# Attention, gate and expert kernel on eight cores: the key weights' quarters ahead of the first tokens in the DMA queue, and both prepared in turn

## The chip, the cores and the metric

The kernel runs on the eight cores of one Trainium2 chip. The metric is the time of one execution on the device, that of the slowest core, in microseconds (us). Engines are called PE (TensorE), DVE (VectorE), ACT (ScalarE), POOL (GpSimd) and SP (SyncE, which here only issues DMAs).

## The reference, cut to what matters

2048 tokens of width 512, 32 heads of 16. The change touches only the first steps: layer norm, and the projection of the tokens on the key weights.

```python
xn = (x - mean(x)) / sqrt(var(x) + 1e-5)
q, k, v = (xn @ Wq.T), (xn @ Wk.T), (xn @ Wv.T)      # (2048, 32 heads, 16)
q, k = rope(q), rope(k)
# chunks of 64 keys: each query's chunk attends to its own chunk and the 3 others
# with the largest q . mean(k); causal softmax inside them
o = softmax(where(allowed & causal, q @ k.T / 4, -1e30)) @ v
o = o * rsqrt(mean(o * o) + 1e-6) * o_norm_weight * sigmoid(xn @ Wg1.T @ Wg2.T)
out = x + o @ Wo.T + expert(xn)                      # one of 8 experts of rank 64
```

## The kernel before, in words

Every core projects all 2048 keys (in its own order of chunks) and 256 queries of its own, then runs attention over 32 heads. The keys are worked on in four blocks of 512 tokens; a block arrives twice, as rows (`x`, for the statistics of layer norm) and transposed (`xt`, for the projections), and 512 input channels are four quarters of 128, with the index k (`KT` is 4).

Layer norm is not applied to the keys. Instead the weights are centred: `weight_mean` on PE multiplies the raw weights by a matrix filled with 1/512, which gives the mean over all 512 channels in PSUM, and `centre(k)` on DVE subtracts it from quarter k. So the mean needs all four quarters, and no quarter can be centred ahead of it. The deviation is applied later, through the rotation tables (`fold`) and at V's copy.

The projection is done in about full float32 precision as three matmuls: a tile is cast to a high part (`token_high`, `weight_high` on ACT, into `xh` and `wh`) and the rest is its low part (`token_low`, `weight_low` on DVE, into `xl` and `wl`). `project_first(0)` on PE does the first projection quarter by quarter: for each k it waits for `wl_done` and `x_split` to count k + 1, and then issues six matmuls (two halves of the output, three products). Behind it PE takes the mean of the value weights, `weight_mean(1)`, which `centre_pair` on DVE waits for, and then the rest of the first block.

The order of the work is written out by hand: each engine has its own list of instructions, and semaphores join them. SP issues all DMAs, in the order of its list, into one queue. Ahead of the first mean PE does `keep_busy(WARM_UP)`, 16 matmuls of 128x128 on the constant matrix, whose result is never used. In the trace a matmul of plain float32 data (the warm-up and the means) has two records, and one of the split parts has one.

Names in the trace: `qstack<-xt` is the load of transposed tokens (their buffer shares the space of `qstack`), `vall<-wqkv` that of key or value weights (`raw` lies in `vall`), `maskq` holds the constant matrix. After the queries are transposed (`turn_queries`, which signals `tp_done`) SP goes on with the loads of the next block.

Of the kernel before, what the change touches and what calls it, by code (L numbers as in the profile page):

```python
# [20 lines left out]
KT = D // P  # L21
# [150 lines left out]
def build(nc, x, xt, xq, wqkv, wlr, wg2, wo, wa, wb, onorm, br, rope, ropeq, krows, cbias, fut, perm, identf, identb, tri,  # L172
# [7 lines left out]
    with ExitStack() as ctx:  # L180
# [3 lines left out]
        def sem(name):  # L184
            return ctx.enter_context(nc.semaphore(name))
# [38 lines left out]
        raw = vall[:, 0:2 * KT * D].rearrange("p (w k n) -> p w k n", w=2, k=KT)  # L224
# [104 lines left out]
        ld_wk = [sem(f"ld_wk{i}") for i in range(KT)]  # L329
# [149 lines left out]
        def _(sp):  # L479
# [10 lines left out]
                sp.dma_start(cs[:, n % 2], rope[:, :, n * BW:(n + 1) * BW]).then_inc(ld_rope[n % 2], 16)  # L490

            for k in range(KT):
                sp.dma_start(xt_sb[:, k, :], xt[:, k, 0:BW]).then_inc(ld_xt0[k], 16)
            for k in range(KT):
                sp.dma_start(raw[:, 0, k, :], wqkv[1, :, k, :]).then_inc(ld_wk[k], 16)
            sp.dma_start(raw[:, 1], wqkv[2]).then_inc(ld_wv, 16)
            load_x(0)
            sp.dma_start(idf[:], identf).then_inc(ld_id, 16)
# [536 lines left out]
        def _(act):  # L1035
# [4 lines left out]
            def token_high(b, k):  # L1040
                if b == 0:
                    act.wait_ge(ld_xt0[k], 16)
                else:
                    act.wait_ge(ld_xt, 16 * b)

                if b > 1 and k == 0:
                    act.wait_ge(v_done, 4 * (b - 1))
                nc.scalar.copy(xh[:, b % 2, k, :], xt_sb[:, k, :]).then_inc(xh_done, 1)  # L1048

            def weight_high(k):  # L1050
                act.wait_ge(w_centred, k + 1)
                nc.scalar.copy(wh[:, 0, k, :], raw[:, 0, k, :]).then_inc(wh_done, 1)
# [32 lines left out]
            nc.scalar.activation(mv[:, 0, 0:1], mean_sb[:, 0:1], ACT.Sqrt).then_inc(sqrt_loaded, 1)  # L1085
            for k in range(KT):
                token_high(0, k)
            for k in range(KT):
                weight_high(k)
            deviations(0)  # L1090
            for i in range(2):
# [171 lines left out]
        def _(dve):  # L1263
            def centre(k):
                dve.wait_ge(w_mean, 1)
                nc.vector.tensor_tensor(raw[:, 0, k, :], raw[:, 0, k, :], ps[:, W_MEAN[0], :], ALU.subtract).then_inc(w_centred, 1)
# [67 lines left out]
            def weight_low(k):  # L1334

                dve.wait_ge(wh_done, k + 1)
                nc.vector.tensor_tensor(wl[:, 0, k, :], raw[:, 0, k, :], wh[:, 0, k, :].bitcast(F32), ALU.subtract).then_inc(wl_done, 1)

            def token_low(b, k):
                n = KT * b + k  # L1340
                dve.wait_ge(xh_done, n + 1)
                nc.vector.tensor_tensor(xl[:, b % 2, k, :], xt_sb[:, k, :], xh[:, b % 2, k, :].bitcast(F32),  # L1342
                                        ALU.subtract).then_inc(x_split, 1)
# [27 lines left out]

            nc.vector.memset(mean_sb, 1.0 / D).then_inc(mean_set, 1)
            nc.vector.memset(tri_sb[:], 0.0).then_inc(tri_zero, 1)
            for k in range(KT):
                token_low(0, k)
            centre(0)
            for k in range(1, KT):
                centre(k)
                weight_low(k - 1)
            weight_low(KT - 1)  # L1380
            dve.wait_ge(sqrt_loaded, 1)
            statistics(0)
            inverse_deviations(0)
# [398 lines left out]
```

## Time and profile before

| | us |
|---|---|
| median of 3 runs | 314.95 (314.64 to 336.87) |
| the profiled execution, its own time | 315.73 |
| span of its slowest core (core 0) | 313.9 |
| spans of all cores | 305.0 to 313.9 |
| PE busy, share of the span | 288.2, 92% |
| DVE busy | 229.0, 73% |
| ACT busy | 180.2, 57% |
| POOL busy | 102.5, 33% |

The span is the time from the first to the last instruction of a core; the execution's own time has 1.8 us more around it. The busy shares are means over stages with different limits: the projections take about the first 140 us, and attention the rest. The page's granted clock of PE is given as a share of 2.4 GHz; it is 0.978 in the mean on core 0.

### The profile page before, as it was taken

What the parts mean: (1) busy time and instruction counts of PE and PEld (TensorE: products, weight loads), DVE (VectorE), ACT (ScalarE), POOL (GpSimd) and SP (SyncE); (2) the same over time, 40 slices, a digit from 0 to 9 for tenths busy, and PEclk for the clock granted to TensorE, in tenths of its full rate; (3) what the DMA queues carried; (4) which work ended last, traced back from release to release, by engine and by line L of the source; (5) the groups of instructions that cost most, each with busy time, mean ns of one, the idle gap of its engine ahead of it and who ended that gap; (6) DMA issues with size and microseconds to landing.
All of it is one profiled execution on the core that took longest, in us unless ns stands there. A gap on an engine that the chain in (4) does not pass through costs nothing.

```text
span 313.9 us, 8926 instructions; the slowest of 8 cores (305.0 to 313.9 us)
## 1 busy us (share of the span) xinstructions
PE 288.2 (92%) x3642; PEld 218.2 (70%) x3642; DVE 229.0 (73%) x660; ACT 180.2 (57%) x266; POOL 102.5 (33%) x84
## 2 busy tenths in 40 slices
PE   8679989999978999993996999999999999999975
PEld 8156768888667878792335777778767677778754
DVE  2194894971989746991279888888889988888453
ACT  4032427052334357450135898999888888889760
POOL 0000778368469964456017010010003040331020
PEclk9869999999999999998799999999999999999999
DMA  6993193999912956999803233343324332241001
GB/s 168 277 245 122 47 284 116 174 223 283 248 35 66 204 159 108 198 237 241 240 2 90 65 102 104 102 104 102 86 73 102 103 100 85 75 104 53 2 2 67
DMA packets 22376, 40.82 MB, mean 130 GB/s; under 512 B 4176, under 2 KB 12112, under 8 KB 21600
## 3 DMA queue, kind: packets, MB, share of 16 engines
q1 hardware_dynamic: 22336, 40.25, 50.4%
q8 instruction: 29, 0.48, 0.7%
q14 instruction: 11, 0.09, 0.1%
HBM read 32.64 MB, written 7.60 MB: 128 GB/s over the span
## 4 chain that ended last, share of the span: by engine, by line
PE 50%; DMA 17%; DVE 12%; SPq 7%; POOL 7%; issue 4%; ACT 2%; POOLq 0%; DVEq 0%
PE ps L774 11%; PE ps L818 11%; PE ps L804 8%; DMA qstack<-xt 6%; PE ps L794 4%; DMA k_parts<-arena 4%; PE ps L913 3%; DMA arena<-wb 3%; DMA vall<-wqkv 3%; POOL arena L465 3%; PE ps L748 3%; SPq L540 3%; PE ps L651 2%; DVE xl L1342 2%; POOL arena L455 2%
## 5 line engine op out<-in xcount | busy, mean ns | idle before, releaser
L1200 ACT ACTIVATE arena<-ps 128x1024 f32<-128x1024 f32 (+1 forms) x96 | 87.9, 918 | 15.1 <-PE ps L794 8.3
L774 PE MATMUL ps<-kstack,qstack 127*32 127x512 bf16 x640 | 80.2, 385 | 0.7
L1504 DVE TENSOR_REDUCE arena<-ps 128x1 f32<-128x512 f32 x96 | 63.9, 688 | 14.7 <-PE ps L774 14.6
L818 PE MATMUL ps<-arena,vall 128*17 128x256 f32 (+3 forms) x1024 | 64.4, 307 | 0.0
L1500 DVE CUSTOM_DVE_ANT_0 ps<-ps,tri_sb 128x512 f32<-128x512 f32 x64 | 44.0, 691 | 13.3 <-PE ps L774 13.3
L818 PEld LDWEIGHTS ps<-arena,vall 128*17 128x17 f32 x1024 | 42.3, 96 | 10.5 <-ACT arena L1200 0.4
L774 PEld LDWEIGHTS ps<-kstack,qstack 127*32 127x32 bf16 x640 | 24.0, 94 | 13.2 <-DVE arena L1504 4.8
L804 PE MATMUL ps<-qstack,kstack 128*128 128x128 bf16 (+3 forms) x384 | 30.8, 225 | 0.6 <-ACT arena L1200 0.6
L804 PEld LDWEIGHTS ps<-qstack,kstack 128*128 128x128 bf16 x384 | 24.5, 98 | 8.7 <-issue 7.5
L472 POOL TENSOR_SCALAR maskq<-arena 128x256 bf16<-128x256 f32 x7 | 7.5, 1068 | 65.8 <-DVE arena L1472 65.7
L1342 DVE TENSOR_TENSOR xl<-qstack,xh 128x512 fp32r<-128x512 f32 x16 | 15.0, 985 | 18.4 <-ACT xh L1048 18.4
L693 PE MATMUL ps<-wh,xh 128*128 128x512 f32 x64 | 25.8, 403 | 1.5 <-ACT vall L1069 1.1
L693 PE MATMUL ps<-wh,xl 128*128 128x512 f32 x64 | 25.0, 390 | 0.0
L693 PE MATMUL ps<-wl,xh 128*128 128x512 f32 x64 | 25.0, 390 | 0.0
L794 PE MATMUL ps<-qstack,kstack 128*32 128x256 bf16 x512 | 23.9, 272 | 0.0
L665 PE MATMUL ps<-xh,wh 128*128 128x512 f32 x56 | 22.6, 404 | 1.1 <-DVE kstack L1362 1.1
L1077 ACT CAST arena<-arena 128x1024 bf16<-128x1024 f32 x8 | 8.3, 1043 | 25.8 <-POOL arena L1621 25.8
L1173 ACT COPY qstack<-ps 32x512 bf16<-32x512 bf16 (+1 forms) x32 | 17.6, 551 | 9.1 <-PE ps L748 8.3
L1670 POOL TENSOR_TENSOR arena<-arena 128x256 f32<-128x256 f32 x8 | 4.9, 612 | 53.9 <-ACT arena L1219 53.9
L665 PE MATMUL ps<-xl,wh 128*128 128x512 f32 x56 | 21.8, 390 | 0.0
L665 PE MATMUL ps<-xh,wl 128*128 128x512 f32 x56 | 21.8, 389 | 0.0
L455 POOL TENSOR_TENSOR arena<-arena 128x1024 bf16<-128x1024 f32 (+1 forms) x9 | 17.9, 1986 | 8.5 <-ACT arena L1082 7.7
(176 smaller groups left out, 558.5 us busy)
## 6 DMA issues: line engine op xcount, KB each, us to landing
k_parts<-arena SPq DMA_DIRECT2D x16, 384.0 KB, 7.7
kstack<-k_parts SPq DMA_DIRECT2D x32, 192.0 KB, 3.2
qstack<-x SPq DMA_DIRECT2D x4, 1024.0 KB, 11.3
kstack<-k_parts SPq DMA_DIRECT2D x32, 128.0 KB, 3.1
qstack<-xt SPq DMA_DIRECT2D x3, 1024.0 KB, 17.3
arena<-rope SPq DMA_DIRECT2D x4, 512.0 KB, 15.1
kstack<-k_parts SPq DMA_DIRECT2D x32, 64.0 KB, 2.9
qstack<-xt SPq DMA_DIRECT2D x4, 256.0 KB, 4.4
```

The costliest lines, as they stand in the source:

```text
L455: ops.tensor_tensor(parts[:, v % 4, :, 2, 0:wd], rot[:, v % 4, :, 0:wd], parts[:, v % 4, :, 1, 0:wd], ALU.subtract).then_inc(lo_done, 1)
L665: mm = pe.matmul(pbank(u, half), a[:, 0, k, m * P:(m + 1) * P], b[:, n % 2, k, :], start=(k == 0 and a is wh and b is xh), stop=(k == KT - ...
L693: mm = pe.matmul(ps[:, V_BANKS[t % len(V_BANKS)], :], a[:, n % 2, k, at:at + P], b[:, 1, k, :], start=(k == 0 and a is xh and b is wh), st ...
L774: mm = pe.matmul(o, qstack[0:P - 1, h, q0:q0 + 32], kstack[0:P - 1, h % RING, key:key + BW], start=True, stop=True, tile_position=(0, at))
L794: mm = pe.matmul(dst[32 * r:32 * r + 32, at:at + q1 - q0], kstack[:, h % RING, k0:k0 + 32], qstack[:, h, q0:q1], start=True, stop=(j > 1), ...
L804: mm = pe.matmul(dst[:, at:at + q1 - q0], kstack[:, h % RING, j * P:(j + 1) * P], qstack[:, h, q0:q1], start=True, stop=(j > 1))
L818: mm = pe.matmul(PV[32 * r:32 * r + VW, q0:q1], v4[:, h, j, :], prob[:, i % PROBS, at:at + q1 - q0], start=(j in PV_FIRST), stop=(j in PV_ ...
L1173: nc.scalar.copy(qstack[KR:P, h:heads[-1] + 1:2, :], MISCB[KR:P, 0:NQ * len(heads)].rearrange("p (h c) -> p h c", c=NQ)).then_inc(misc_rea ...
L1200: nc.scalar.activation(prob[:, i % PROBS, 0:WIDTH[g]], s2_pair(i)[:, 0:WIDTH[g]], ACT.Exp, scale=float(HD) ** -0.5).then_inc(exp_done, 1)
L1342: nc.vector.tensor_tensor(xl[:, b % 2, k, :], xt_sb[:, k, :], xh[:, b % 2, k, :].bitcast(F32), ALU.subtract).then_inc(x_split, 1)
L1500: nc.vector.tensor_tensor_reduce(out=S1[i % 2], in0=S1[i % 2], in1=tri_sb[:], scale=1.0, scalar=-SENT, op0=ALU.add, op1=ALU.max, accum_out ...
L1504: nc.vector.tensor_reduce(mxp[:, h % 2, n:n + 1], S1[i % 2], AX.X, ALU.max).then_inc(s1_read, 1)
```

## The change

SP issues the four quarters of the key weights first and the four quarters of the first tokens second. ACT casts token quarter k and weight quarter k in turn. DVE centres and splits in turn too: it no longer does the four token quarters in a row at the start. PE, POOL and everything behind these steps keep their order.

```diff
@@ SP
             for k in range(KT):
+                sp.dma_start(raw[:, 0, k, :], wqkv[1, :, k, :]).then_inc(ld_wk[k], 16)
+            for k in range(KT):
                 sp.dma_start(xt_sb[:, k, :], xt[:, k, 0:BW]).then_inc(ld_xt0[k], 16)
-            for k in range(KT):
-                sp.dma_start(raw[:, 0, k, :], wqkv[1, :, k, :]).then_inc(ld_wk[k], 16)
             sp.dma_start(raw[:, 1], wqkv[2]).then_inc(ld_wv, 16)
             load_x(0)
@@ ACT
             for k in range(KT):
                 token_high(0, k)
-            for k in range(KT):
                 weight_high(k)
             deviations(0)
@@ DVE
+            centre(0)
             for k in range(KT):
                 token_low(0, k)
-            centre(0)
-            for k in range(1, KT):
-                centre(k)
-                weight_low(k - 1)
-            weight_low(KT - 1)
+                if k + 1 < KT:
+                    centre(k + 1)
+                weight_low(k)
             dve.wait_ge(sqrt_loaded, 1)
             statistics(0)
```

DVE before, from its two memsets to the statistics of x. `xl` is a token's low part, `wl` a weight's, and `vall<-vall,ps` is the centring of a quarter:

```order
L1373 MEMSET tri_sb 128x256
L1342 TENSOR_TENSOR xl<-qstack,xh 128x512 x4
L1266 TENSOR_TENSOR vall<-vall,ps 128x512 x2
L1337 TENSOR_TENSOR wl<-vall,wh 128x512
L1266 TENSOR_TENSOR vall<-vall,ps 128x512
L1337 TENSOR_TENSOR wl<-vall,wh 128x512
L1266 TENSOR_TENSOR vall<-vall,ps 128x512
L1337 TENSOR_TENSOR wl<-vall,wh 128x512 x2
L1276 BN_STATS arena<-qstack 128x6 x4
```

DVE after, the same place (line numbers are one lower):

```order
L1265 TENSOR_TENSOR vall<-vall,ps 128x512
L1341 TENSOR_TENSOR xl<-qstack,xh 128x512
L1265 TENSOR_TENSOR vall<-vall,ps 128x512
L1336 TENSOR_TENSOR wl<-vall,wh 128x512
L1341 TENSOR_TENSOR xl<-qstack,xh 128x512
L1265 TENSOR_TENSOR vall<-vall,ps 128x512
L1336 TENSOR_TENSOR wl<-vall,wh 128x512
L1341 TENSOR_TENSOR xl<-qstack,xh 128x512
L1265 TENSOR_TENSOR vall<-vall,ps 128x512
L1336 TENSOR_TENSOR wl<-vall,wh 128x512
L1341 TENSOR_TENSOR xl<-qstack,xh 128x512
L1336 TENSOR_TENSOR wl<-vall,wh 128x512
```

The four token operations stood ahead of the first centring, and three of them now stand between the centrings, the last behind them; two operations of another kind lie between one weight quarter and the next, where there was one.

ACT before, from the table load to the square root of the deviations:

```order
L1085 ACT_TABLE_LOAD
L1085 ACTIVATE arena<-maskq 128x1
L1048 CAST xh<-qstack 128x512 x4
L1052 CAST wh<-vall 128x512 x4
L1038 ACTIVATE arena<-arena 128x4
```

ACT after, the same place:

```order
L1085 ACT_TABLE_LOAD
L1085 ACTIVATE arena<-maskq 128x1
L1048 CAST xh<-qstack 128x512
L1052 CAST wh<-vall 128x512
L1048 CAST xh<-qstack 128x512
L1052 CAST wh<-vall 128x512
L1048 CAST xh<-qstack 128x512
L1052 CAST wh<-vall 128x512
L1048 CAST xh<-qstack 128x512
L1052 CAST wh<-vall 128x512
L1038 ACTIVATE arena<-arena 128x4
```

The cast of token quarter 1 now stands behind the cast of weight quarter 0, and so on: a token's cast waits in the queue for the weights' centring.

## Rows read from the trace of the kernel before

**Rows 1.** Page, part 4: the chain of waits, share of the span by engine.

```profile
PE 50%; DMA 17%; DVE 12%; SPq 7%; POOL 7%; issue 4%; ACT 2%; POOLq 0%; DVEq 0%
```

**Rows 2.** Chain of waits, core 0, first 32 us: start, us, what.

```profile
4.02 9.59 DMA vall<-wqkv
...
13.65 1.95 PE ps L618 x2
...
15.63 0.70 DVE vall L1266
...
17.75 7.10 PE ps L651 x24
24.85 3.45 PE ps L618 x8
...
28.32 2.36 DVE vall L1270 x2
```

**Rows 3.** Timeline, core 0, ACT: start, us, what, [idle before, releaser].

```profile
7.26 1.35 ACT L1048 CAST xh<-qstack 128x512 fp32r<-128x512 f32 x2 [2.14 <-DMA qstack<-xt]
...
31.66 2.18 ACT L1048 CAST xh<-qstack 128x512 fp32r<-128x512 f32 x4
```

**Rows 4.** Timeline, core 0, PE, first 12 us.

```profile
1.06 6.66 PE L608 MATMUL ps<-maskq 128*128 128x128 f32 x32 [1.06 <-DVE maskq L1372]
8.93 2.84 PE L618 MATMUL ps<-vall,maskq 128*128 128x512 f32 x6 [1.21 <-DMA vall<-wqkv]
```

**Rows 5.** Timeline, core 2, PE: the mean of the key weights.

```profile
10.53 6.88 PE L618 MATMUL ps<-vall,maskq 128*128 128x512 f32 x8 [3.00 <-DMA vall<-wqkv]
```

**Rows 6.** Timeline, core 0, DVE, 17 to 26 us.

```profile
17.61 0.68 DVE L1266 TENSOR_TENSOR vall<-vall,ps 128x512 f32<-128x512 f32 x1
...
19.41 1.46 DVE L1337 TENSOR_TENSOR wl<-vall,wh 128x512 fp32r<-128x512 f32 x2
20.78 2.47 DVE L1276 BATCH_NORM_STATS2 arena<-qstack 128x6 f32<-128x512 f32 x4
...
24.35 1.00 DVE L1292 TENSOR_SCALAR qstack<-qstack,arena 128x512 f32<-128x512 f32 x2
```

**Rows 7.** Stretches, core 0: busy us of the five engines, PEclk, DMA, GB/s.

```profile
17.70:20.50 2.80, 2.75 (x7) 2.18 (x8) 2.72 (x5) 1.24 (x2) 0.00 (x0) 0.50 1.05 225
20.50:24.80 4.30, 4.30 (x20) 3.56 (x19) 3.92 (x12) 0.20 (x1) 0.00 (x0) 0.98 0.92 251
```

**Rows 8.** Line 482 (first load of x), core 0, up to 30 us.

```profile
L482 SPq DMA_DIRECT2D qstack<-x x1: 637/637/637, 6.2 to 6.2; - x1
...
DMA to landing us min/median/max: 13.6/13.6/13.6
```

**Rows 9.** Line 487 (second tokens), core 0, up to 30 us.

```profile
L487 SPq DMA_DIRECT2D qstack<-xt x1: 556/556/556, 9.4 to 9.4; - x1
...
DMA to landing us min/median/max: 17.3/17.3/17.3
```

**Rows 10.** Timeline, core 4, DVE: the value weights are centred.

```profile
30.72 2.35 DVE L1270 TENSOR_TENSOR vall<-vall,ps 128x1024 f32<-128x1024 f32 x2 [3.23 <-PE ps L618]
```

**Rows 11.** Timeline, core 7, DVE: statistics, and the value weights' centring.

```profile
18.90 2.47 DVE L1276 BATCH_NORM_STATS2 arena<-qstack 128x6 f32<-128x512 f32 x4
...
26.41 2.35 DVE L1270 TENSOR_TENSOR vall<-vall,ps 128x1024 f32<-128x1024 f32 x2 [2.94 <-PE ps L618]
```

**Rows 12.** Timeline, core 0, PE: the first matmul of line 913.

```profile
148.03 3.75 PE L913 MATMUL ps<-arena 128*128 128x512 f32 x4 [5.48 <-DMA arena<-wb]
```

**Rows 13.** Timeline, core 4, PE: the first matmul of line 913.

```profile
146.41 3.64 PE L913 MATMUL ps<-arena 128*128 128x512 f32 x4 [3.68 <-DMA arena<-wb]
```

**Rows 14.** Timeline, core 7, PE: the first matmul of line 913.

```profile
144.55 3.05 PE L913 MATMUL ps<-arena 128*128 128x512 f32 x4 [3.19 <-DMA arena<-wb]
```

**Rows 15.** Chain of waits, core 0, near 60 us.

```profile
59.27 18.79 DMA qstack<-xt
```

## The prediction

> **What bounds the kernel now.** I read the chain of waits first, then the timelines of TensorE (PE), VectorE (DVE), ScalarE (ACT) over the first 32 us, then the landing times of the DMAs, then the other cores. PE has half of the chain and DMA a sixth [rows 1], so the whole is a PE kernel; but the change touches only the first 20 us, and what it is worth must be read there. The chain starts with a transfer: the fourth quarter of the key weights, issued at 4.02, lands 9.59 us later at 13.61 [rows 2]. Its last mean matmul follows (1.95 us, to 15.60), then the first centring on DVE at 15.63, the cast on ACT and the low part on DVE, then the first projection (24 matmul records, 17.75 to 24.85), then the mean of the value weights (3.45 us, to 28.30), then the centring of the value weights at 28.32 [rows 2]. From there the chain runs through V's casts, the second block of tokens and the rotations. So the moment to watch is the start of that centring (I call it M, 28.32 on core 0): the work after M is the same in both kernels, and stands behind M in engine order.
>
> The token quarters, which are issued first, are there long before anybody needs them: the last two casts of tokens start at 7.26 and run back to back but for a wait [rows 3], so the last quarter landed by 8.0. The row lasts 1.35 us and a cast 0.62, so the second began at 7.26 + 1.35 - 0.62 = 7.99. The tokens are then used at 17.75. The weights, which start a serial chain (mean over all four quarters, centre, cast, low part), come last. The queue order is wrong for this chain by what the rows say; the question is how much of the lead survives.
>
> **The change part by part.**
>
> (a) The order in the DMA queue. Four issues of 256 KB swap with four issues of 256 KB; nothing is added, and what stands behind them in SP's queue (value weights, x, identity, rope, second tokens) has the same bytes ahead of it as before. So I let the weights' quarters land when the tokens' did, the last at 8.0, and the tokens' quarters when the weights' did, the last at 13.6 [rows 2, 3]. PE does its 32 warm-up records from 1.06 to 7.72 [rows 4]; the mean follows in order. It then has three quarters at hand and the fourth before it wants it. Its 8 records take 3.45 us at full clock (the value weights' mean is the same instruction group [rows 2]; six of the eight took 2.84 [rows 4]). I take 7.72 + 3.45 + about 0.1 = 11.3 for the end of the mean, against 15.60. **4.3 us earlier.** If the clock fell after the warm-up, these 8 records would take 6.88 us, as they did on core 2 [rows 5], and the mean would end at 14.6; but on core 2 PE had sat idle for 3.00 us before them, and now it doesn't sit idle at all. I take the full clock.
>
> (b) The order on DVE and ACT. Before, the four token low parts lay under the wait for weights and cost nothing. Now DVE does centre 0, token 0, centre 1, weight 0, token 1, centre 2, weight 1, token 2, centre 3, weight 2, token 3, weight 3: 12 operations where 8 stood on the path. Four operations of this kind start 0.60 us apart (17.61 to 19.41 is three steps [rows 6]) and the last lasts 0.68. So the first weight quarter is ready after 3 x 0.60 + 0.68 = 2.5 us, at 13.8 (before: 17.75 - 15.63 = 2.1 after the first centring); the quarters follow 1.8 us apart, at 15.6, 17.4 and 18.6 (the last has one operation less ahead of it). ACT's eight casts of 0.62 fit beside it, each one is wanted about 1.2 us after its input. The last tokens land at 13.6, their cast is wanted at 11.3 + 10 x 0.60 = 17.3, so their lateness is hidden with 3 us to spare.
>
> (c) The first projection. Before it ran 24 records in 7.10 us [rows 2]: PE had been idle for 2.1 us, the granted clock was 0.50 (1.2 GHz) from 17.70 to 20.50, seven records started in it, and 0.98 after it, with 20 more (other records too) in 4.30 us [rows 7]. At the low level a record takes 2.80 / 6.6 = 0.43 us, at the high one (24.85 - 20.50) / 17.4 = 0.25. Now it starts at 13.85, after 2.5 us of idleness, so I give it the same 2.7 us at the low level: the first quarter's six records end at 16.4. The second quarter is then there (15.6) and takes 6 x 0.25 = 1.5, to 17.9; the third (ready 17.4) ends at 19.4; the fourth (ready 18.6) at 20.9. With a full clock from the start the end would be DVE's 18.6 + 1.5 = 20.1. I take 20.9 against 24.85: **4.0 us earlier.** The value weights' mean then ends at 20.9 + 3.45 = 24.35; its operand stands ahead of x in the queue, and x lands at 19.8 (next).
>
> (d) What is late next. DVE is free for the statistics of x at 18.6, but x was issued at 6.2 and took 13.6 us [rows 8]: it is there at 19.8, and nothing moves it forward. Before it was hidden, since DVE came at 20.78. From the statistics' start to the end of the queries' normalisation took 25.35 - 20.78 = 4.57 us [rows 6]; so DVE is done at 24.4, together with PE. **M comes at 24.4 instead of 28.32: 3.9 us earlier.** Next in turn are the second tokens, issued at 9.4, 17.3 us to land [rows 9], so there at 26.7; ACT casts them at 31.66 before [rows 3], at 27.8 after. They hold with 1.1 us to spare. From M on all the work moves by the same 3.9 us, with SP's queue too: its next loads wait for the queries' transposes on PE, which stand behind M.
>
> Both ends for this sum: if x lands a microsecond later, M moves by 2.9; if core 0 behaves as core 4 would, more. On core 4, M was at 30.72 [rows 10], as its mean ran at the low clock; if M there becomes 24.4 as well the gain is 6.3. On core 7, M was at 26.41, and its statistics started at 18.90 [rows 11]; even with that start unchanged M comes at 18.90 + 4.57 = 23.5, a gain of 2.9. So 2.9 to 6.3 by core, 3.9 on the slowest one.
>
> **The sum.** The profiled execution took 315.73 us with 313.9 of span on core 0 (the table above); minus 3.9 it is 311.8. The median of the runs shown is 314.95, 0.8 below the profiled one, so the forecast is 314.95 - 3.9 = **311.1**. A change within 2% is 6.3 us, which is about what a measurement of this kernel can tell from no change.
>
> **A rule that speaks against it.** What the rows show first: PE starts at 1.2 GHz after a wait of about 2 us on core 0, and got back to 2.4 GHz after 2.8 us of matmuls without a pause [rows 7]. Now PE gets its projection in four bursts of 1.5 us that can't start closer than 1.8 us apart. The Trainium skill, "TensorE: Matmul & The Clock Gate", section "HAM oscillation — how this bites in real kernels", says that a kernel whose K tiles are separated by waits falls back to the low clock at each tile and pays for every one of them. By that rule the projection would be at the low clock throughout; by the row it isn't, since at the low clock a quarter takes 6 x 0.43 = 2.6 us, more than DVE's 1.8, so PE has no gaps as long as it is slow. What it would give is worked out as the second rival.
>
> **The rivals.**
>
> *The lead is lost in the DMA stage.* Between M and the first expert output (PE line 913, which waits for the weights wb) the cores don't keep their order: core 0 has M at 28.32 and the matmul at 148.03, core 4 M at 30.72 and the matmul at 146.41, core 7 M at 26.41 and the matmul at 144.55 [rows 2, 10 to 14]. The stage lasts 119.7, 115.7 and 118.1 us, so where a core stands at M says little on where it stands there; one transfer of tokens alone took 18.79 us on the chain [rows 15]. If the stage's length is set by what the cores together ask of the memory, a lead of one core can be waited away. Against: each of these transfers is issued after a wait on work behind M, and all eight cores move, so the queue as a whole starts earlier. If it holds, 0 to 2.5 us of the 3.9 are left, about 1.3: 313.7.
>
> *The clock stays down: slower than before.* The first projection is all at 1.2 GHz, 13.85 + 24 x 0.43 = 24.2, and the value weights' mean behind it too, 6.88 us [rows 5], to 31.1. M is then 2.8 us later than before: 317.7. It decides from the point where the low clock lasts beyond 25.5: with the projection's end at 24.2, PE must be done by 28.3, 0.65 us more than the 3.45 that the mean takes at full clock, and each microsecond at the low level costs it half of one. Against it: after 17.70 the clock was back within 2.8 us [rows 7], and PE has no pause at the low level.
>
> *The change doesn't do what it says*: the quarters share the queue's engines with what comes behind, and landing needn't follow issue. If the fourth weight quarter lands as late as it did, 13.6, all is as before, with the four token operations (2.4 us) now on the path of DVE: the first weight quarter 0.4 us later, the end of DVE's work at 15.6 + 7.3 = 22.9, PE's projection from 18.1 to 25.2, and M 0.4 us later than it was: 315.3.
>
> **How the numbers follow.** The sum as forecast (a gain of 3 to 5 us), 0.60; more than that, since the slowest core may be one with a gain like core 4's, 0.07, at 309; lost in the DMA stage 0.22, at 313.7; clock down 0.08, at 317.7; no effect 0.03, at 315.3. Eight in ten: from 308.6 to 315.3, which takes in the forecast's own bounds, the part-lost case and no effect, and leaves out the slow clock and a gain beyond 6.3. Faster by over 2% needs the gain of the best core on all of them: 0.07. Slower by over 2% needs more than the slow clock: 0.03. Within 2%: 0.90.
>
> **What the changed profile would show.** The mean's eight records following the warm-up without a wait for a DMA, ending at 11 to 11.5; the first projection's first record at about 14, with small waits for DVE inside it; its end at 20 to 21; the statistics of x waiting for a DMA, at about 19.8; M at 24.4; the queries' transposes and SP's next loads 3.9 us earlier; then the same distance at line 913 (144.1 on core 0). The forecast is wrong if M comes early but line 913 doesn't (DMA stage), if the records of the first projection take 0.43 us beyond 16.5 (clock), or if the weights' fourth quarter lands after 10.

## The result and the profile after

The changed kernel is faster by 1.0%: the ratio of its time to that of before is 0.990, with an interval of 0.9873 to 0.9926, so 2.3 to 4.0 us less, 3.2 us in the middle. Both were timed 20 times. The medians of all of these (312.21 and 323.83 us) can't be compared, since more than half of before's runs fell on executions in which one die ran at a lower clock; the undisturbed ones have medians of 311.8 and 314.8 us, and the ratio comes from those. The profiled execution took 311.53 us; its slowest core is now core 2 with a span of 309.7 (before core 0 with 313.9), and the mean span of the eight cores went from 309.1 to 306.1.

PE's timeline on core 0, for [rows 4] and the first projection of [rows 2]. The columns are start, duration, line and operation, and in brackets the idle time before and what ended it:

```profile
1.06 6.29 PE L608 MATMUL ps<-maskq 128*128 128x128 f32 x32 [1.06 <-DVE maskq L1371]
7.18 3.87 PE L618 MATMUL ps<-vall,maskq 128*128 128x512 f32 x8
13.63 0.50 PE L651 MATMUL ps<-xh,wh 128*128 128x512 f32 x1 [2.58 <-DVE wl L1336]
...
15.43 0.50 PE L651 MATMUL ps<-xh,wh 128*128 128x512 f32 x1
...
17.23 0.50 PE L651 MATMUL ps<-xh,wh 128*128 128x512 f32 x1
```

The mean's eight records follow the warm-up without a wait, 7.18 to 11.05 (forecast 11.3). They do so on all eight cores, and take 3.60 to 3.87 us there, at the full clock. The first projection starts at 13.63 (forecast 13.85), in bursts that begin 1.8 us apart as the weights' quarters come. The mean of the value weights, for [rows 2]:

```profile
20.09 3.60 PE L618 MATMUL ps<-vall,maskq 128*128 128x512 f32 x8
```

It starts at 20.09 and ends at 23.7, with the first projection done in 6.5 us where 7.1 were needed before and 7.05 were forecast. ACT's casts, for [rows 3]:

```profile
10.30 0.62 ACT L1048 CAST xh<-qstack 128x512 fp32r<-128x512 f32 x1 [8.06 <-DMA qstack<-xt]
...
15.34 0.62 ACT L1048 CAST xh<-qstack 128x512 fp32r<-128x512 f32 x1
...
27.91 2.18 ACT L1048 CAST xh<-qstack 128x512 fp32r<-128x512 f32 x4
```

The first token quarter now lands at 10.3, and the last one is cast at 15.34 in its turn. DVE, for [rows 6]:

```profile
11.09 0.69 DVE L1265 TENSOR_TENSOR vall<-vall,ps 128x512 f32<-128x512 f32 x1 [9.82 <-PE ps L618]
...
17.70 0.68 DVE L1336 TENSOR_TENSOR wl<-vall,wh 128x512 fp32r<-128x512 f32 x1
20.08 2.47 DVE L1275 BATCH_NORM_STATS2 arena<-qstack 128x6 f32<-128x512 f32 x4 [1.70 <-DMA qstack<-x]
...
24.58 2.34 DVE L1269 TENSOR_TENSOR vall<-vall,ps 128x1024 f32<-128x1024 f32 x2
```

Centring starts at 11.09, the last low part ends at 18.4, and then DVE waits 1.70 us for x: the statistics start at 20.08 and M, the start of the value weights' centring, is at 24.58 (forecast 24.4, before 28.32). On cores 4 and 7, for [rows 10] and [rows 11], M is at 24.29 and 23.21:

```profile
24.29 2.35 DVE L1269 TENSOR_TENSOR vall<-vall,ps 128x1024 f32<-128x1024 f32 x2 [1.18 <-PE ps L618]
```

```profile
23.21 2.34 DVE L1269 TENSOR_TENSOR vall<-vall,ps 128x1024 f32<-128x1024 f32 x2
```

The clock on core 0, for [rows 7], and then the same on core 2. The number after POOL's is the granted clock as a share of 2.4 GHz:

```profile
11.00:13.60 2.60, 0.05 (x1) 0.00 (x0) 2.51 (x5) 1.73 (x4) 0.00 (x0) 1.00 1.04 354
13.60:16.40 2.80, 2.63 (x10) 1.89 (x11) 2.80 (x5) 1.69 (x4) 0.00 (x0) 1.00 0.88 230
16.40:20.10 3.70, 3.56 (x16) 2.58 (x16) 2.00 (x5) 0.62 (x1) 0.00 (x0) 1.00 0.84 320
```

```profile
14.10:17.00 2.90, 2.87 (x7) 2.30 (x8) 2.81 (x5) 2.30 (x5) 0.00 (x0) 0.50 0.95 305
17.00:22.40 5.40, 5.40 (x20) 4.29 (x19) 2.11 (x5) 0.62 (x1) 0.00 (x0) 0.73 0.94 279
```

On core 0 PE was idle for 2.58 us and stayed at 2.4 GHz through all four bursts. On core 2, where it had been idle for 3.33 us, it ran at 1.2 GHz from 14.1 to about 20 (0.73 is the mean of 5.4 us at both levels). Core 2 is not the only one. On core 4 (and alike on core 3) PE had the same idle time as on core 0, and then ran at 1.2 GHz:

```profile
13.54 0.80 PE L651 MATMUL ps<-xh,wh 128*128 128x512 f32 x1 [2.58 <-DVE wl L1336]
```

```profile
13.50:16.80 3.30, 3.26 (x8) 2.61 (x9) 3.30 (x6) 1.98 (x5) 0.00 (x0) 0.50 0.97 330
```

Its first projection ended at 20.65 and the value weights' mean at 24.25, and M waited for that mean, not for x (the 1.18 us in core 4's row above).

The second tokens, for [rows 9]:

```profile
L487 SPq DMA_DIRECT2D qstack<-xt x1: 556/556/556, 17.8 to 17.8; - x1
...
DMA to landing us min/median/max: 8.3/8.3/8.3
```

They are issued at 17.8, 8.4 us later than before, and land at 26.1 instead of 26.7. The first matmul of line 913 on cores 0, 4 and 7, for [rows 12] to [rows 14]:

```profile
141.16 3.75 PE L913 MATMUL ps<-arena 128*128 128x512 f32 x4 [5.39 <-DMA arena<-wb]
```

```profile
141.33 3.75 PE L913 MATMUL ps<-arena 128*128 128x512 f32 x4 [4.37 <-DMA arena<-wb]
```

```profile
138.33 3.35 PE L913 MATMUL ps<-arena 128*128 128x512 f32 x4 [2.38 <-DMA arena<-wb]
```

The chain of waits is that of core 2 now. It no longer starts with the weights but with x, which is the step that the forecast had named as the next one (its shares by engine, for [rows 1], and its first pieces):

```profile
PE 47%; DMA 17%; DVE 13%; POOL 9%; issue 5%; SPq 5%; ACT 2%; POOLq 0%; DVEq 0%
```

```profile
7.71 14.57 DMA qstack<-x
...
22.38 2.48 DVE arena L1275 x4
...
25.96 1.00 DVE qstack L1291 x2
26.96 2.27 DVE vall L1269 x2
```

### The profile page after: what moved, and what is told of

Same layout as the page of the kernel before. It is cut to its first block, busy times and chain, and to the rows that moved or that the text cites. A ratio compares the mean times of both kernels' runs of the same rounds, so it can differ in the third digit from the quotient of the medians.

```text
span 309.7 us, 8926 instructions; the slowest of 8 cores (301.8 to 309.7 us)
## 1 busy us (share of the span) xinstructions
PE 287.8 (93%) x3642; PEld 218.8 (71%) x3642; DVE 228.8 (74%) x660; ACT 180.1 (58%) x266; POOL 102.6 (33%) x84
## 4 chain that ended last, share of the span: by engine, by line
PE 47%; DMA 17%; DVE 13%; POOL 9%; issue 5%; SPq 5%; ACT 2%; POOLq 0%; DVEq 0%
PE ps L774 12%; PE ps L818 11%; PE ps L804 8%; DMA qstack<-xt 5%; DMA qstack<-x 5%; DMA k_parts<-arena 5%; PE ps L794 4%; PE ps L913 3%; POOL arena L465 3%; PE ps L748 3%; DMA arena<-wb 3%; POOL arena L455 3%; DVE arena L1275 2%; DVE xl L1341 2%; PE ps L979 2%
## 5 line engine op out<-in xcount | busy, mean ns | idle before, releaser
L1502 DVE TENSOR_REDUCE arena<-ps 128x1 f32<-128x512 f32 x96 | 63.9, 687 | 14.7 <-PE ps L774 14.6
L818 PEld LDWEIGHTS ps<-arena,vall 128*17 128x17 f32 x1024 | 42.4, 97 | 10.5 <-ACT arena L1199 0.4
L804 PE MATMUL ps<-qstack,kstack 128*128 128x128 bf16 (+3 forms) x384 | 30.8, 225 | 0.6 <-ACT arena L1199 0.6
L1341 DVE TENSOR_TENSOR xl<-qstack,xh 128x512 fp32r<-128x512 f32 x16 | 15.0, 984 | 13.9 <-ACT xh L1048 13.8
L1077 ACT CAST arena<-arena 128x1024 bf16<-128x1024 f32 x8 | 8.3, 1043 | 26.6 <-POOL arena L1619 26.6
```

Of the source, the lines that this page charges most:

```text
L804: mm = pe.matmul(dst[:, at:at + q1 - q0], kstack[:, h % RING, j * P:(j + 1) * P], qstack[:, h, q0:q1], start=True, stop=(j > 1))
L818: mm = pe.matmul(PV[32 * r:32 * r + VW, q0:q1], v4[:, h, j, :], prob[:, i % PROBS, at:at + q1 - q0], start=(j in PV_FIRST), stop=(j in PV_ ...
L1502: nc.vector.tensor_reduce(mxp[:, h % 2, n:n + 1], S1[i % 2], AX.X, ALU.max).then_inc(s1_read, 1)
```

## Where M and the later stages stand in every kernel

All numbers are from each kernel's profiled execution, as means over its eight cores: M, the first matmul of line 913, and the span. The ratio is that of the timed executions to those of the kernel before on the same chip.

| kernel | M | line 913 | span | ratio (interval) |
|---|---|---|---|---|
| before | 28.57 | 144.61 | 309.1 | |
| changed | 24.51 | 140.84 | 306.1 | 0.990 (0.9873 to 0.9926) |
| q_only | 27.44 | 143.10 | 308.1 | 0.9973 (0.9938 to 1.0009) |
| order_only | 29.80 | 147.18 | 312.0 | 1.0019 (0.9977 to 1.0061) |
| shift_back | 27.41 | 144.18 | 309.1 | 0.994 (0.9916 to 0.9964) |
| shift_full | 28.77 | 145.11 | 309.9 | 0.9948 (0.9914 to 0.9982) |
| shift_after | 39.19 | 157.70 | 323.1 | 1.0327 (1.025 to 1.0403) |
| shift_before_24 | 34.11 | 148.86 | 313.5 | 1.0094 (1.0059 to 1.0129) |
| shift_before | 38.98 | 155.64 | 320.1 | 1.0349 (1.0296 to 1.0403) |
| xt_late | 28.48 | 143.72 | 308.4 | 0.9946 (0.9919 to 0.9973) |
| xt_late_rope | 29.22 | 146.54 | 311.7 | 1.0022 (0.9991 to 1.0053) |
| xt_free | 24.50 | 141.83 | 306.5 | 0.9892 (0.9843 to 0.9941) |
| x_early | 25.79 | 141.35 | 305.9 | 0.9876 (0.9827 to 0.9925) |
| warm8_centre | 24.10 | 140.72 | 305.8 | 0.9852 (0.9802 to 0.9901) |
| v_low_dve | 24.67 | 139.28 | 304.1 | 0.9828 (0.9781 to 0.9876) |
| v_low_centre | 23.36 | 140.23 | 305.6 | 0.9858 (0.9812 to 0.9904) |

The span minus the time of line 913 is 164.4 to 165.4 us in all sixteen rows: what a kernel gains or loses, it has by then, but for a microsecond (before and the changed kernel are 164.4 and 165.2). From M to line 913 it is 114.6 to 118.5 us, with nothing in the edits that would order the kernels so; one execution's way through this stage is good to about 2 us either side.

## The experiments

**One half of the change at a time.** q_only, with the DMA calls shortened in the diff:

```diff
-            for k in range(KT):  ld_xt0 quarters
-            for k in range(KT):  ld_wk quarters
+            for k in range(KT):  ld_wk quarters
+            for k in range(KT):  ld_xt0 quarters
```

> Only the order in the DMA queue is changed; ACT and DVE keep the order of before (all four token quarters first, then the weights). Theory (both halves are needed): in the changed kernel the last token quarter landed at about 15 us, so DVE, which must do the four token low parts first, gets to the first centring at about 16.3 instead of 15.63 although the mean is ready at 11. First projection from about 18.5, M (start of the value weights' centring) at 28.5 to 29.2, time 0 to 1 us over before (ratio 1.000 to 1.003). Rival (the queue order alone does it): M at 24.5, ratio 0.990.

On core 0 of q_only, DVE does the four token operations first, as before; then the first centring; and then PE's timeline:

```profile
11.12 0.69 DVE L1342 TENSOR_TENSOR xl<-qstack,xh 128x512 fp32r<-128x512 f32 x1 [9.85 <-ACT xh L1048]
...
16.33 0.69 DVE L1342 TENSOR_TENSOR xl<-qstack,xh 128x512 fp32r<-128x512 f32 x1 [1.39 <-ACT xh L1048]
16.94 1.28 DVE L1266 TENSOR_TENSOR vall<-vall,ps 128x512 f32<-128x512 f32 x2
```

```profile
9.35 1.13 PE L618 MATMUL ps<-vall,maskq 128*128 128x512 f32 x2 [0.46 <-DMA vall<-wqkv]
19.05 0.80 PE L651 MATMUL ps<-xh,wh 128*128 128x512 f32 x1 [8.58 <-DVE wl L1337]
```

The mean was ready at 10.5, but DVE stood in its order behind the last token quarter, so the first centring started at 16.94 and the projection at 19.05, behind an idle time of 8.58 us. On cores where the tokens landed early it went better (core 2: M at 26.6, against 30.8 on core 0). In the mean M came 1.1 us earlier than before, where none or a little later had been expected, and the ratio can't be told from 1. The rival is out: its 0.990 lies outside the interval.

order_only is the changed kernel with the old queue order:

```diff
-            for k in range(KT):  ld_wk quarters
-            for k in range(KT):  ld_xt0 quarters
+            for k in range(KT):  ld_xt0 quarters
+            for k in range(KT):  ld_wk quarters
```

> Only ACT and DVE take token and weight quarters in turn; the DMA queue keeps the order of before. Theory: the mean still ends at 15.6, and the four token operations now stand on DVE's path, so the first projection starts 0.4 us later and M is 0 to 0.5 us later: ratio 1.000 to 1.002. Rival (working in turn is worth something by itself, as PE gets its quarters evenly): M 1 us or more earlier, ratio under 0.997.

```profile
16.86 0.69 DVE L1265 TENSOR_TENSOR vall<-vall,ps 128x512 f32<-128x512 f32 x1 [15.59 <-PE ps L618]
...
23.48 0.68 DVE L1336 TENSOR_TENSOR wl<-vall,wh 128x512 fp32r<-128x512 f32 x1
24.08 2.46 DVE L1275 BATCH_NORM_STATS2 arena<-qstack 128x6 f32<-128x512 f32 x4
```

DVE on core 0: the first centring at 16.86, the last low part done at 24.2, 7.3 us for twelve operations in place of 5.2 for eight. M is later by 1.2 us in the mean, more than the 0 to 0.5 expected, and the time is not better (1.0019). The order on DVE and ACT is worth nothing alone, it only lets the queue order act: alone, the queue order gave 1.1 us of M, and both together 4.1.

**What a microsecond of M is worth.** shift_back, shift_full and shift_after put M of the changed kernel back, shift_before and shift_before_24 delay that of the kernel before, all with matmuls whose result isn't used:

```diff
             project_first(0)
+            keep_busy(14)      # 19 in shift_full, 70 in shift_after, 48 in shift_before, 24 in shift_before_24
             weight_mean(1)
```

> The changed kernel with 14 more warm-up matmuls (28 records of about 0.17 us, 4.7 us of PE) between the first projection and the mean of the value weights; their result is not used. M goes back to about 28.4 on core 0, all else of the change stays. Theory (the gain is M's, and passes on from M to the end): the whole gain is gone, ratio 0.998 to 1.002. Rival (the gain comes from another place, or the DMA stage absorbs shifts of M): the ratio stays between 0.990 and 0.995.

> As shift_back, with 19 warm-up matmuls more than the changed kernel instead of 14: in shift_back a record took 0.12 us and not the 0.17 assumed, so M had come only to 27.4 in the mean of the cores (before 28.6, changed 24.5), and the time stayed 0.6% under before. Now M should stand at 28.2 to 28.6. Theory A (the whole gain is M's): ratio 0.998 to 1.003. Theory B (a part, about 1.7 us, comes from the second tokens' load being issued at 17.5 instead of 10, as xt_late suggested with its ratio of 0.9946): ratio 0.993 to 0.996 though M is where it was.

> The kernel before, with 48 warm-up matmuls (96 records of about 0.115 us, 11 us of PE) between the first projection and the mean of the value weights; their result isn't used. The first 24.85 us, the queue and the landings stay as they are; only M is later, by about 11 us. It measures what a microsecond of M costs at the end, apart from everything else that the change does. Theory (M passes on one for one): time +10 to +12 us, ratio 1.032 to 1.038. Rival (the DMA stage behind M absorbs a part of a shift, which would explain a gain of 3.2 us for 4.1 us of M): a slope of 0.8 or less, ratio 1.028 or less.

> The changed kernel with 70 warm-up matmuls (140 records, about 15 us) between the first projection and the mean of the value weights, so that M stands at 39 in the mean of the cores, where shift_before has it (38.98, ratio 1.0349). Both have M far behind everything that the queue does in the first 30 us. Theory A (only M counts; the 0.5% that shift_full kept was scatter): ratio 1.030 to 1.038. Theory B (the changed order of loads and casts is worth 1 to 2 us apart from M): 1.025 to 1.030.

> The kernel before with 24 warm-up matmuls at the same place, half the dose of shift_before: M 5.2 us later. Theory A (one for one): +5.2 us, ratio 1.015 to 1.018. Rival (small shifts are absorbed and only large ones pass, so that the way from M to the end has a slack of a microsecond or two): ratio under 1.013.

PE's timeline on core 0 of shift_before, with the warm-up records in between:

```profile
26.10 10.88 PE L608 MATMUL ps<-maskq 128*128 128x128 f32 x96
36.82 3.60 PE L618 MATMUL ps<-vall,maskq 128*128 128x512 f32 x8
```

With M later by 10.4 us (38.98 against 28.57) the time rose by 3.5%, 11.0 us (9.3 to 12.7): one for one. From the changed kernel to shift_after M moved by 14.7 us and the ratio by 0.043, 13.4 us, 0.9 for one. With half the dose, 5.5 us, shift_before_24 lost only 3.0 (1.9 to 4.1), under the one-for-one expectation; its own profiled execution is 4.3 us later at line 913. In the other direction the change moved M by 4.1 and the time by 3.2, 0.8 for one. shift_back, at 1.2 us before the old M, kept 1.9 us of 3.2, and shift_full, with M where it had been, kept 1.6 (0.6 to 2.7), against the theory.

But over the executions behind its ratio the mean core of shift_full had a span of 308.6 us and that of the kernel before, timed beside it, 309.1, each with a standard error of 0.3, so it is the slowest core of the eight that was less slow, and not all of them that were faster. Read in this way, over many executions, the other kernels follow M too. Against the kernel before, timed beside each, the mean core moved by +1.2 us in order_only (M by +1.2), -1.1 in shift_back (-1.2), -0.8 in q_only (-1.1) and +9.6 in shift_before (+10.4), each good to about 1 us; only shift_before_24 falls out, with +2.5 for 5.5.

At M = 39 the two kernels can't be told apart (1.0327 and 1.0349, intervals of 0.005 to 0.008 on either side). That most of the gain is M's is shown by size and sign. On the slowest core, which is what the metric counts, a share of up to half is not given back when M goes back; whether that is scatter between builds or another effect of the change stays open.

**The second tokens.** The forecast had missed that SP issues this load only when the first tokens' low parts are done (`load_xt(1)` waits for `x_split` to count 4), which the change moves from about 9.3 to 17.8. Three kernels bear on it. xt_late and xt_late_rope delay the load in the kernel before:

```diff
             def load_xt(b):
                 sp.wait_ge(x_split, KT * b)
+                if b == 1:
+                    sp.wait_ge(wl_done, KT)
@@ xt_late_rope, beside it
-            load_xt(1)
             load_rope(1)
+            load_xt(1)
```

> Before, with one wait more on SP: the load of the second tokens is issued only when all four low parts of the key weights are done, at about 20.9 us instead of 9.4. It stands for a wait that the changed kernel lengthened (there the load was issued at 17.8 on core 0, as it waits for the first tokens' low parts, which are done later). Theory (the wait costs nothing, since a load issued late finds the queue emptier and lands in 10 to 11 us): landing at 31 to 32 where ACT casts at 31.66, time +0 to +0.7 us, ratio 1.000 to 1.002. Rival (a landing takes its 17.3 us wherever it is issued): landing at 38, +6 us, ratio 1.02.

> xt_late with the load of the second rotation tables issued ahead of the waiting load, not behind it: only the second tokens are late (about 21 us), the tables leave at about 9. Theory B (a late load of tokens helps): ratio 0.993 to 0.997 again. Theory A (M decides; xt_late's 0.5% was chance or the tables'): ratio 0.998 to 1.002.

They came out on either side of 1 (0.9946 and 1.0022), with the load issued at 21.5 and 22.0 in the mean. The interval of xt_late leaves out 1, although its M is that of before: a build can differ by 0.5% for a reason that no run here shows, half as much as the whole change. The second differs from the first only in where 512 KB of tables stand, and M in its profiled execution was 0.7 us later. Neither shows a cost, and the rival of a landing that always takes 17.3 us, with a ratio of 1.02, is out. xt_free takes the wait away from the changed kernel by loading into another buffer:

```diff
             def load_xt(b):
-                sp.wait_ge(x_split, KT * b)
-                sp.dma_start(xt_sb, ...)
+                if b > 1:
+                    sp.wait_ge(x_split, KT * b)
+                sp.dma_start(xt_two if b == 1 else xt_sb, ...)   # xt_two: two slots of the key parts
```

> The changed kernel with the second tokens loaded into a buffer that is free at that time (two slots of the key parts), so that their load no longer waits for the first tokens' low parts: it is issued at about 9 us, as before the change, and not at 17.5. Theory A (the later issue costs and gives nothing): ratio to before 0.988 to 0.992, as the changed kernel. Theory B (the late issue is itself worth up to 1.7 us, as shift_full's 0.9948 with M where it was would say): ratio 0.994 to 0.997. Theory C (the late issue costs): under 0.988.

The load, on core 0 of xt_free:

```profile
L489 SPq DMA_DIRECT2D arena<-xt x1: 602/602/602, 8.3 to 8.3; - x1
...
DMA to landing us min/median/max: 17.3/17.3/17.3
```

Issued at 8.3 it took 17.3 us, to 25.6; in the changed kernel it was issued at 17.8 and took 8.3, to 26.1. M is the same (24.50 and 24.51), and the ratio is 0.9892 against 0.990. So the missed wait neither costs nor gives anything that can be seen within the interval of 0.005 either side: a load issued earlier only stands in the queue longer.

**What bounds M now.** x_early puts x ahead of the value weights:

```diff
-            sp.dma_start(raw[:, 1], wqkv[2]).then_inc(ld_wv, 16)
             load_x(0)
+            sp.dma_start(raw[:, 1], wqkv[2]).then_inc(ld_wv, 16)
```

> The changed kernel with the load of x issued ahead of the value weights instead of behind them. In the changed kernel DVE waited 0.2 to 3.4 us for x, and PE had the value weights' mean ready 0.7 us before M in the mean of the cores (23.8 against 24.5). Theory (x's landing is what bounds M now): x lands at about 17, the statistics start when DVE is free (17.2 to 19), M is at 23.8 by PE, 0.7 us earlier, ratio to before 0.986 to 0.989. Rival (the value weights, now landing at 20, hold PE instead): M unchanged at 24.5 or later, ratio 0.990.

```profile
21.95 5.40 PE L618 MATMUL ps<-vall,maskq 128*128 128x512 f32 x8 [2.00 <-DMA vall<-wqkv]
```

PE on core 5 of x_early: it now waits 2.00 us for the value weights, and runs their mean at the low clock (5.40 us instead of 3.60). M was at 25.79 in the mean, later than in the changed kernel; the rival's mechanism held. The time (0.9876) can't be told from the changed kernel's. x and the value weights are wanted at nearly the same moment, and whichever is issued second comes at about 20 or later.

warm8_centre:

```diff
-WARM_UP = 16
+WARM_UP = 8
             statistics(0)
-            inverse_deviations(0)
-            normalise_queries()
             centre_pair(0)
             centre_pair(1)
+            inverse_deviations(0)
+            normalise_queries()
```

> The changed kernel with 8 warm-up matmuls instead of 16, and DVE centring the value weights right behind the statistics of x, ahead of the inverse deviations and the normalisation of the queries. In the changed kernel PE did its warm-up until 7.4 and the mean until 11.0 although the weights' quarters were there by about 8; the statistics end 3.0 us after x has landed and the normalisation 4.5. Theory: the mean ends at 9 to 9.5 (bounded by the landing of the fourth quarter), the first projection starts at 12 (bounded by the first tokens, which landed at 8 to 11.5), M at about 23 (x at 19.8 and 3.0 behind it), 1.5 us earlier than in the changed kernel: ratio to before 0.984 to 0.987. Rival (fewer warm-up matmuls leave PE at 1.2 GHz in the mean: its 8 records then take 6.9 us, to 11 or later): M at 24 or later, ratio 0.989 to 0.992.

PE, and then DVE, on core 0 of warm8_centre:

```profile
9.71 1.12 PE L618 MATMUL ps<-vall,maskq 128*128 128x512 f32 x2 [1.50 <-DMA vall<-wqkv]
...
32.79 1.09 PE L638 MATMUL ps<-idf,qstack 128*128 128x128 f32 x8 [1.32 <-DVE qstack L1291]
```

```profile
22.19 2.47 DVE L1275 BATCH_NORM_STATS2 arena<-qstack 128x6 f32<-128x512 f32 x4 [4.00 <-DMA qstack<-x]
...
27.65 5.08 DVE L1291 TENSOR_SCALAR qstack<-qstack,arena 128x512 f32<-128x512 f32 x2
```

The shorter warm-up bought nothing: the fourth quarter of the weights came at 9.7 and the mean ended at 10.8, where it ends at 11.05 in the changed kernel. M was 0.4 us earlier in the mean, not 1.5, and the normalisation took 5.08 us beside POOL where it takes 1.00 alone, so PE's transposes waited 1.32 us. POOL ran its two subtractions for 4.90 us of that time. The ratio of 0.9852 is lower than the changed kernel's, with intervals that overlap.

**The low parts of the value weights.** In the changed kernel POOL's two subtractions for the value weights run beside DVE's four token operations on core 0; POOL first, then DVE:

```profile
26.96 5.17 POOL L1603 TENSOR_TENSOR wl<-vall,wh 128x1024 fp32r<-128x1024 f32 x2 [26.51 <-ACT wh L1092]
```

```profile
28.56 5.32 DVE L1341 TENSOR_TENSOR xl<-qstack,xh 128x512 fp32r<-128x512 f32 x4 [1.64 <-ACT xh L1048]
```

Four operations of 0.6 us take 5.32 there. v_low_dve moves the two subtractions to DVE:

```diff
@@ POOL
-            for i in range(2):
-                pool.wait_ge(wh_done, KT + i + 1)
-                nc.gpsimd.tensor_tensor(wl[:, 1, ...], raw[:, 1, ...], wh[:, 1, ...], ALU.subtract).then_inc(wlv_done, 1)
@@ DVE
             centre_pair(0)
             centre_pair(1)
+            for i in range(2):
+                dve.wait_ge(wh_done, KT + i + 1)
+                nc.vector.tensor_tensor(wl[:, 1, ...], raw[:, 1, ...], wh[:, 1, ...], ALU.subtract).then_inc(wlv_done, 1)
```

> The changed kernel with the low parts of the value weights done on DVE (two operations of 128x1024) instead of POOL. In the changed kernel the two subtractions take POOL 5.2 us, and DVE's four token low parts beside them take 5.3 us instead of the 2.5 that they take when POOL is quiet; PE waits up to 2.8 us for POOL's result. Theory: DVE does all six in about 2.4 + 2.5 us, the fold of the first block comes 1.5 to 2 us earlier than the changed kernel's 33.7, ratio to before 0.983 to 0.986. Rival (the fold isn't what the rotations wait for, or DVE waits for ACT's casts between): 0.988 to 0.991.

```profile
26.78 2.36 DVE L1387 TENSOR_TENSOR wl<-vall,wh 128x1024 fp32r<-128x1024 f32 x2
29.06 2.49 DVE L1341 TENSOR_TENSOR xl<-qstack,xh 128x512 fp32r<-128x512 f32 x4
31.47 1.22 DVE L1300 TENSOR_TENSOR arena<-arena,ps 128x1024 f32<-128x1024 f32 x1
```

DVE on core 0 of v_low_dve: the two subtractions take 2.36 us and the four token operations behind them 2.49. The fold of the first block comes at 31.7 in the mean of the cores instead of 33.7, line 913 at 139.3 instead of 140.8, and the ratio is 0.9828 (0.9781 to 0.9876), the lowest of all kernels here: 5.4 us under before. Against the changed kernel it is 2.3 us in the middle, with intervals that just touch; the two rows of durations above show what was removed, the 2.3 us are less sure. v_low_centre adds the order of warm8_centre to it:

```diff
             statistics(0)
-            inverse_deviations(0)
-            normalise_queries()
             centre_pair(0)
             centre_pair(1)
             ...
+            inverse_deviations(0)
+            normalise_queries()
```

> v_low_dve with DVE centring and splitting the value weights ahead of the inverse deviations and the normalisation of the queries. Theory: M is no longer held by the normalisation, 0.4 us earlier than in v_low_dve in the mean of the cores; with POOL quiet the normalisation takes 1.0 us and not the 5.1 that it took beside POOL in warm8_centre; PE's transposes of the queries come at 30 to 31. Ratio to v_low_dve 0.998 to 1.000, to before 0.981 to 0.986. Rival (the queries' transposes now hold PE and SP's next loads): 0.3 us or more behind v_low_dve.

M came 1.3 us earlier than in v_low_dve (23.36), but the fold 0.5 us later (32.2), and the ratio of 0.9858 is 0.003 higher: the rival's side, within the intervals. On core 0 the normalisation took 1.68 us, while POOL cleared a buffer, where 5.08 had been needed beside POOL's subtractions; the 1.0 expected was not reached. With the normalisation behind the centring, M is no longer what the rotations wait for.

## Why the prediction was right or wrong

**The queue (a).** Right in its end: the mean ended at 11.05 against 11.3, without a wait for the fourth quarter and at full clock. Its parts missed in opposite directions, which is luck: the mean could start at 7.18 instead of 7.72, and its records took 3.87 us instead of 3.45. The landing of the fourth quarter at 8.0 is not borne out either: with the same first eight loads PE got it at 9.35 on core 0 of q_only and at 9.71 on core 0 of warm8_centre. PE first wants it about 10, so it was hidden with half a microsecond or so to spare, and not with the two of the forecast (an estimate, as these are other executions).

**DVE and ACT (b).** Right: first weight quarter at 13.6 (13.8), DVE done at 18.4 (18.6). The tokens' last quarter was cast at 15.34, 1.8 us ahead of its low part at 17.10. That both halves are needed was only argued there; q_only and order_only show it.

**The first projection (c).** Nearly right in size, wrong in the clock on core 0: 2.7 us at 1.2 GHz were assumed and there were none. DVE's pace was then the bound, and the end came at 20.1, the value given for a full clock. On three cores of the eight the low clock came: for 3.4 us on cores 3 and 4, near the 2.7 assumed, and to about 20 on core 2, longer than assumed. So the clock rival's mechanism held in part. On core 2 it cost nothing, since x held M there until 26.9. On core 4 M waited 1.18 us for PE; as the forecast had worked with a low clock, its 24.4 fits that core (24.29) as well. What decides between the levels the rows don't show: cores 0, 1, 6 and 7 had the same 2.58 us of idleness as cores 3 and 4, and kept the full clock.

The forecast also set a rule beside this step ("By that rule the projection would be at the low clock throughout") and argued against it. The rule was applied too widely there: in the case that the Trainium skill describes ("TensorE: Matmul & The Clock Gate", section "HAM oscillation — how this bites in real kernels") each wait between K tiles is longer than the tile's own compute, while here, on core 0, the first pause is 0.14 us (15.29 to 15.43) behind a burst of 1.66 us. On core 0 no burst was at the low clock and on core 2 most were, so this trace neither repeats that case nor excludes it.

**What is late next (d).** Right: DVE waits for x, M on core 0 at 24.58 against 24.4, and on core 7 a gain of 3.2 us against 2.9 forecast. On core 4 the gain of M was 6.4 us against 6.3. On core 2 x landed only at 22.3 instead of 20, and it was the slowest core of the execution shown, with the latest M (26.88) and the latest line 913 (143.72).

**The queue once more.** Wrong: "nothing is added" in (a) overlooked SP's wait on the first tokens' low parts, and (d) had the second tokens landing at 26.7 from an issue at 9.4. They were issued at 17.8. They landed at 26.1 all the same, and xt_free shows no cost of the late issue. The step failed, and its number came out right by another way, which is luck.

**The sum.** This is where the forecast is off. The step that failed is the one from M to the end, "From M on all the work moves by the same 3.9 us", and the term is the 3.9 taken off the time: 3.2 us arrived (2.3 to 4.0). M moved by 4.1 us in the mean of the cores, line 913 by 3.8, the spans by 3.0. So of the 1.1 us that went missing in the profiled executions only 0.3 went between M and line 913, where the first rival had looked for it, and 0.8 behind line 913, where no rival had. That the whole lead arrives had been assumed from the order of the work, not read from a row. The delays show the same: the large ones pass 0.9 to 1 for one (shift_after, shift_before), the smaller moves between 0.4 and 0.8 (shift_full, shift_back, shift_before_24, the change itself). Where the rest goes stays open, and the shortfall is small beside the scatter: 3.9 lies just inside the interval, and the two profiled executions by themselves differ by 4.2 us (315.73 and 311.53).

## What to carry to other kernels

In this busy queue what was issued first also landed first: what starts the longest serial chain goes first, but here it only paid once the consumers' own lists were put in the same order too. Before costing a reordered load, look at what its issuer waits for: moving the operation that a load waits for moves every later load in that list too. And when a wait goes, read what the next one is (here x, and behind M POOL beside DVE): removing the second brought the ratio from 0.990 to 0.9828, with intervals that just touch.

## What the runs showed of the hardware that was not expected

- DVE is held up beside POOL: four subtractions of 128x512 took 5.32 us on DVE while POOL ran two of 128x1024 (5.17 us), and 2.49 us when POOL was quiet; two normalisations took 5.08 us beside POOL's subtractions and 1.00 with POOL idle.
- A load's time to land is mostly its place in the queue: the second tokens took 17.3 us from an issue at 8.3, and 8.3 us from one at 17.8.
- After the same 2.58 us of idleness the same bursts of matmuls ran at 2.4 GHz on cores 0, 1, 6 and 7 and at 1.2 GHz for their first 3.4 us on cores 3 and 4, in one execution; on core 5 they ran at 2.4 GHz after 2.82 us, and on core 2 at 1.2 GHz for some 6 us after 3.33.
- From line 913 to the end all kernels took 164.4 to 165.4 us in the mean of the cores, while the stage from M to there took 114.8 to 118.5 us in kernels with the same work in it.
